# Transposes of the unit matrix in TensorE's waits during the set-up of a gated graph cell

## Chip, cores and metric

The kernel runs on one core of one Trainium2 chip. The metric is the device time of one execution in microseconds (us); the median of several runs is compared.

## The reference, cut to what matters

For each of 512 sessions of 50 items, a row of an embedding table of 12,501 x 128 is fetched for each item, and one step of a gated graph cell is taken on it, all in fp32:

```python
hidden = emb[items]                                            # 512 x 50 x 128
input_in  = A[:, :, :n] @ (hidden @ w_in.T + b_in) + b_iah     # n = 50
input_out = A[:, :, n:] @ (hidden @ w_out.T + b_out) + b_oah
gi = concatenate([input_in, input_out], 2) @ w_ih.T + b_ih     # 3 x 128 columns
gh = hidden @ w_hh.T + b_hh
resetgate = sigmoid(i_r + h_r)
inputgate = sigmoid(i_i + h_i)
newgate = tanh(i_n + resetgate * h_n)
return newgate + inputgate * (hidden - newgate)
```

## The kernel before

The 512 sessions are taken in 64 chunks of 8 (400 columns: 8 sessions x 50 items); two chunks share one load of A. The loop over the chunks is the same code for all, four chunks to a round, with the first four and the last four written out. Every engine has its own list of instructions, in the order written, and semaphores tie the lists together.

In a chunk TensorE first forms A's products with the gathered rows (`aggregate`, L637, sixteen passes of 150 columns over 64 rows, into ps_uh, which also turns the rows over), and then the gates (`gate`, L652). The weights of input and of A's two directions are multiplied with each other once, ahead of the loop, so that a gate is a sum of products of 128 x 128 weights with 400 columns. Each fp32 product is made of three products of fp32r halves (hi with hi, lo with hi, hi with lo), so hn takes 3 passes, r and z 9 each and in 6. `add_rows` (L659) adds the biases times the row sums of A, from v_rows. The aggregate of a chunk runs within the step of the chunk before it, between the row-sum passes.

The set-up ahead of the loop is what the diff touches. On TensorE, in order:

1. a wait for the unit matrix `ident` (made by GpSimd, L277 and L279), then for the item numbers; four transposes of these (L601) into ps_uh, from which VectorE makes the gathers' indices idx_all (L425); GpSimd then issues the gathers of the embedding rows h_nat (L298), four for each chunk
2. a wait for the weights' loads (`weights_in`); nine transposes of weight blocks (L608 to L610) into ps_r, ps_z and ps_hn, which ScalarE copies out as w_ihT (L318, L319)
3. a wait for these copies; the two products of weights (L664, L665), two passes of 384 columns each, which ScalarE and VectorE then split into C_hi and C_lo
4. `aggregate(0, 0, 0, 0)`: waits for the gathered rows of the first chunk and for AT, A transposed by VectorE (L486) after its row sums (L457)
5. `row_sum_rows()`: six passes of 384 columns into ps_in (L617, L619), copied out by ScalarE (v_hi, L363) and made into v_rows by VectorE (L538 to L542, which ends with the signal `setup_done`)
6. the first chunk's gates; its row-sum passes wait for `setup_done`

ps_in is written by nothing ahead of L617 and read by nothing ahead of L363. VectorE's list goes on after v_rows with the row sums of the second load of A (L457), its transpose, and then the first chunk's t (L557), hT_lo (L524) and u_lo (L533) of the second chunk.

Of the kernel before, what the change touches and what calls it, by code (L numbers as in the profile page):

```python
# [21 lines left out]
def gnn_cell_kernel(nc, A, items, emb, w_in, b_in, w_out, b_out, w_ih, w_hh, b_ih, b_hh, b_iah, b_oah, out):  # L22
# [9 lines left out]
    V, H = emb.shape  # L32
# [30 lines left out]
    with ctx:  # L63
        def sb(name, shape, dt=fp32):
            return ctx.enter_context(nc.sbuf_tensor(name, shape, dt))

        def bank(name):
            return ctx.enter_context(nc.psum_tensor(name, [128, BANK], fp32))
# [8 lines left out]
        ident = sb("ident", [128, 128])  # L77
# [54 lines left out]
        ps_in = bank("ps_in")  # L132
# [61 lines left out]
        def chunks(eng, step):  # L194

            for j in range(RING):
                step(j, 0, j)
            with eng.Fori(1, NCH // RING - 1) as m:
                for j in range(RING):
                    step(RING * m + j, m, j)  # L200
            for j in range(RING):
                step(NCH - RING + j, NCH // RING - 1, j)

        def number(c):
            return isinstance(c, int)

        def store_square(eng, k, hq):

            rows = out_pairs[bass.ds(k, 1), hq, :, :, :].rearrange("k t tb h -> (k t) tb h")
            eng.dma_start(rows, oT[hq * SQ:hq * SQ + SQ, :, :]).then_inc(out_stored, 16)  # L210

        def load_direction(eng, k, at_pair, d):

            for s in range(2):
                for q in range(2):
                    at = s * HALF + q * SQ
                    eng.dma_start(A_sq[at_pair][at:at + PART, d, :, 0:PART],
                                  A_squares[bass.ds(k, 1), s, q, :, :, d, :].rearrange("k i n j -> (k i) n j"))\
                       .then_inc(A_loaded[at_pair], 16)
# [4 lines left out]
        @block.sync  # L224
        def _(sp):
            sp.dma_start(items_sb[:, :], items_rows).then_inc(items_in, 16)

            def load_A(k, at_pair):
                for s in range(2):
                    for q in range(2):  # L230
                        at = s * HALF + q * SQ
                        for d in range(2):
                            sp.dma_start(A_sq[at_pair][at:at + PART, d, :, 0:PART],
                                         A_squares[bass.ds(k, 1), s, q, :, :, d, :].rearrange("k i n j -> (k i) n j"))\
                              .then_inc(A_loaded[at_pair], 16)

            sp.wait_ge(A_zeroed[0], 1)
            load_direction(sp, 0, 0, 0)

            def load_column(at, b):  # L240
                with nc.allow_non_contiguous_dma(reason="a bias, once, a feature on each partition"):
                    sp.dma_start(at, b.rearrange("(g p) -> p g", p=128)).then_inc(biases_in, 16)

            for n, b in enumerate((b_in, b_out, b_iah, b_oah)):
                load_column(b_sb[:, n:n + 1], b)
            sp.wait_ge(rows_zeroed, 1)
            sp.dma_start(bg_rows[0:1, :], b_ih.rearrange("(o k) -> o k", o=1)).then_inc(biases_in, 16)
            sp.dma_start(bg_rows[1:2, 0:2 * H], b_hh[0:2 * H].rearrange("(o k) -> o k", o=1)).then_inc(biases_in, 16)
            load_column(bhn_sb[:, 0:1], b_hh[2 * H:3 * H])
            sp.wait_ge(A_zeroed[1], 1)  # L250
            load_A(1, 1)

            def store(k):

                sp.wait_ge(outT_done, k + 1)
                for hq in range(4):
                    store_square(sp, k, hq)

            def step(c, m, j):
                k, par = 2 * m + j // 2, j % 2  # L260

                if par == 0 and not (number(c) and c + 4 >= NCH):
                    sp.wait_ge(AT_made, k + 1)
                    load_A(k + 2, j // 2)
                if par == 0 and not (number(c) and c < 2):
                    store(k - 1)

            chunks(sp, step)
            sp.wait_ge(outT_done, NP)
            for hq in range(2):  # L270
                store_square(sp, NP - 1, hq)
            sp.wait_ge(out_stored, 64 * (NCH // 2))
# [321 lines left out]

        @block.tensor
        def _(pe):
            pe.wait_ge(ident_made, 2)

            pe.wait_ge(items_step, 4)
            for g in range(CTILES):  # L600
# [1 line left out]
                                    ident[:, :])  # L602
            last.then_inc(items_transposed, 1)

            pe.wait_ge(weights_in, 64)
            for g in range(G):
                at = slice(g * H, g * H + H)
# [5 lines left out]
            def row_sum_rows():  # L613

                pe.wait_ge(b_rows_made, 1)
                for d in range(2):
                    pe.matmul(ps_in[:, 0:G * H], b_rows[:, d, :], w_ihT[:, d, :], start=d == 0, stop=False)  # L617
                pe.wait_ge(ones_step, 2)
                pe.matmul(ps_in[:, 0:G * H], ones_rows[:, :], bg_rows[:, :], start=False, stop=True).then_inc(rows_done, 1)  # L619

            def aggregate(c, k, m, j):

                pe.wait_ge(h_loaded[j], 16 * CTILES * (m + 1))
                pe.wait_ge(AT_made, k + 1)
                if not (number(c) and c < 1):
                    pe.wait_ge(u_lo_made, c)
                    pe.wait_ge(hT_copied, c)
                else:
                    pe.wait_ge(idx_made, 4)
                if number(c) and c < 3:  # L630
                    pe.wait_ge(unit_put, k + 1)
                for g in range(CTILES):
                    for s in range(2):
                        rows = slice(s * HALF, s * HALF + HALF)
                        uh = ps_uh[:, 2 * s + g // 2, 0:3 * P2].rearrange("p (d g b i) -> p g d b i", d=3, g=2, b=2)
                        at = 2 * (j % 2 * CTILES + g)
                        last = pe.matmul(uh[:, g % 2], h_nat[j][rows, g, :], AT[j // 2][rows, :, at:at + 2, 0:PART],  # L637
                                         start=True, stop=True)
                last.then_inc(agg_done, 1)
# [20 lines left out]
                                 rs_bd[j // 2][rows, j % 2 * CT // 2:j % 2 * CT // 2 + CT // 2], start=start, stop=stop, skip_group_check=True)  # L660


            pe.wait_ge(w_ihT_copied, 1)
            pe.matmul(ps_r[:, 0:G * H], w_in_sb[:, :], w_ihT[:, 0, :], start=True, stop=True)  # L664
            pe.matmul(ps_z[:, 0:G * H], w_out_sb[:, :], w_ihT[:, 1, :], start=True, stop=True).then_inc(C_done, 1)  # L665
            aggregate(0, 0, 0, 0)
            row_sum_rows()

# [61 lines left out]
```

## Time and profile before

| | |
|---|---|
| median of 3 runs | 456.01 us (455.74 to 456.51) |
| profiled execution | 458.45 us, span 456.7 us |
| TensorE busy | 439.9 us, 96% of the span |
| VectorE, ScalarE, GpSimd busy | 376.2, 207.9, 260.0 us |

The span goes from the first to the last instruction in the trace, and the execution's time has some 1.7 us around it. Times in the rows count from the start of the span. PE is TensorE's matmuls, PEld its weight loads (which overlap PE), DVE VectorE, ACT ScalarE, POOL GpSimd. A fp32 matmul stands in the trace as two passes, a transpose and a matmul of fp32r operands as one. The ends of matmuls are modelled: passes of one stream overlap in the rows, and it is the starts that give the pace.

### The profile page before, as it was taken

The page shows a single profiled execution, that of the slowest core. Times are in us where ns is not written, and L with a number is a line of the kernel's source. Part 1 is how long each engine was busy: PE and PEld are TensorE (multiplying, and loading weights), DVE is VectorE, ACT ScalarE, POOL GpSimd, SP SyncE. Part 2 cuts the span into 40 slices and gives each one's busy share as a digit, 9 for nine tenths or more (in the row PEclk, how much of TensorE's full clock was granted, in tenths as well). Part 3 has the DMA queues.
Part 4 walks back from the last instruction along what each step waited for, and adds up shares of the span by engine and source line. Part 5 has one row for each costly group of instructions (what it writes and reads, how often), then busy time and mean ns, then how long its engine had stood idle before and what let it go on. Part 6 is the DMA issues. An engine that isn't in the chain of part 4 may idle for free.

```text
span 456.7 us, 10590 instructions
## 1 busy us (share of the span) xinstructions
PE 439.9 (96%) x3159; PEld 410.2 (90%) x3159; DVE 376.2 (82%) x644; ACT 207.9 (46%) x424; POOL 260.0 (57%) x266
## 2 busy tenths in 40 slices
PE   3899999999999999999999999999999999999993
PEld 2499999999999999999999999999999999999992
DVE  6569888888988888898888889888888988888873
ACT  2335444544544454455445445544544554454441
POOL 5777766655655665665566556556655665664000
PEclk9999999999999999999999999999999999999997
DMA  5552665554565555555655545555554465555115
GB/s 109 76 80 50 96 96 88 89 87 76 77 94 86 92 87 88 74 83 84 95 88 90 86 77 80 90 89 88 89 86 77 78 94 89 87 88 88 20 19 72
DMA packets 218289, 37.49 MB, mean 82 GB/s; under 512 B 213538, under 2 KB 215204, under 8 KB 218276
## 3 DMA queue, kind: packets, MB, share of 16 engines
q1 hardware_dynamic: 205744, 23.10, 37.6%
q0 software_dynamic: 8192, 13.15, 14.3%
q10 hardware_dynamic: 4340, 1.09, 1.1%
q8 instruction: 5, 0.08, 0.1%
q14 instruction: 8, 0.07, 0.0%
HBM read 27.85 MB, written 13.11 MB: 90 GB/s over the span
## 4 chain that ended last, share of the span: by engine, by line
PE 95%; DMA 1%; DVE 1%; issue 1%; POOL 0%; ACT 0%; POOLq 0%; DVEq 0%
PE ps_r L652 23%; PE ps_z L652 23%; PE ps_in L652 18%; PE ps_uh L637 14%; PE ps_hn L652 8%; PE ps_r L659 5%; PE ps_in L659 2%; PE ps_z L659 1%; DMA h_nat<-in_L_rec_emb_dram,idx_all 1%; PE ps_in L617 1%; DMA items_sb<-in_r_items_dram 1%; PE ps_in L619 0%; DVE idx_all L425 0%; POOL h_nat L298 0%; PE ps_uh L601 0%
## 5 line engine op out<-in xcount | busy, mean ns | idle before, releaser
L298 POOL DMA_INDIRECT h_nat<-in_L_rec_emb_dram,idx_all x256 | 257.5, 1006 | 158.0 <-PE ps_uh L637 88.2
L373 ACT ACTIVATE r_sb<-ps_r 128x400 f32<-128x400 f32 x64 | 32.3, 505 | 193.8 <-PE ps_r L659 193.8
L637 PE MATMUL ps_uh<-AT,h_nat 64*128 64x150 f32 x1024 | 84.9, 291 | 1.6 <-DMA h_nat<-in_L_rec_emb_dram,idx_all 1.6
L637 PEld LDWEIGHTS ps_uh<-AT,h_nat 64*128 64x128 f32 x1024 | 75.9, 187 | 2.7 <-DMA h_nat<-in_L_rec_emb_dram,idx_all 2.7
L557 DVE SCALAR_TENSOR_TENSOR t_sb<-ps_hn,bhn_sb,r_sb 128x400 f32<-128x400 f32 x64 | 39.4, 616 | 45.5 <-ACT r_sb L373 45.5
L533 DVE TENSOR_TENSOR u_lo<-ps_uh,u_hi 128x800 fp32r<-128x800 f32 x64 | 62.7, 980 | 0.1
L352 ACT ACTIVATE u_hi<-ps_uh 128x800 fp32r<-128x800 f32 x64 | 54.8, 857 | 0.0
L652 PE MATMUL ps_in<-u_hi,C_hi 128*128 128x400 f32 x128 | 50.9, 398 | 0.0
L382 ACT ACTIVATE n_sb<-p_sb 128x400 f32<-128x400 f32 x64 | 34.5, 539 | 30.9 <-DVE p_sb L564 30.9
L524 DVE TENSOR_TENSOR hT_lo<-hT,hT_hi 128x400 fp32r<-128x400 f32 x64 | 36.8, 576 | 13.8 <-ACT hT L343 12.4
L659 PE MATMUL ps_z<-rs_bd,v_rows 64*128 64x200 f32 x128 | 45.4, 355 | 0.0
L659 PE MATMUL ps_r<-rs_bd,v_rows 64*128 64x200 f32 x128 | 45.4, 354 | 0.0
L486 DVE STREAM_TRANSPOSE AT<-A_sq 128x1024 f32<-128x1024 f32 x32 | 39.9, 1245 | 6.1 <-DVE A_sq L477 5.9
L652 PE MATMUL ps_r<-u_hi,C_hi 128*128 128x400 f32 x128 | 44.5, 348 | 0.0
L652 PE MATMUL ps_in<-u_hi,C_lo 128*128 128x400 f32 x128 | 44.2, 345 | 0.0
L652 PE MATMUL ps_r<-u_hi,C_lo 128*128 128x400 f32 x128 | 44.1, 345 | 0.0
L652 PE MATMUL ps_in<-u_lo,C_hi 128*128 128x400 f32 x128 | 44.1, 345 | 0.0
L652 PE MATMUL ps_z<-u_hi,C_lo 128*128 128x400 f32 x128 | 44.1, 344 | 0.0
L652 PE MATMUL ps_r<-u_lo,C_hi 128*128 128x400 f32 x128 | 44.0, 344 | 0.0
L652 PE MATMUL ps_z<-u_lo,C_hi 128*128 128x400 f32 x128 | 44.0, 344 | 0.0
L652 PE MATMUL ps_z<-u_hi,C_hi 128*128 128x400 f32 x128 | 43.9, 343 | 0.0
L659 PEld LDWEIGHTS ps_r<-rs_bd,v_rows 64*128 64x128 f32 x128 | 23.5, 184 | 16.9 <-issue 16.9
(98 smaller groups left out, 984.3 us busy)
## 6 DMA issues: line engine op xcount, KB each, us to landing
out_dram<-oT SPq DMA_DIRECT2D x126, 100.0 KB
A_sq<-in_r_A_dram SPq DMA_DIRECT2D x252, 39.1 KB
h_nat<-in_L_rec_emb_dram,idx_all POOLq DMA_INDIRECT x256, 3.2
w_ih_sb<-in_L_rec_w_ih_dram ACTq DMA_DIRECT2D x1, 384.0 KB, 3.5
out_dram<-oT ACTq DMA_DIRECT2D x2, 100.0 KB
w_hh_sb<-in_L_rec_w_hh_dram ACTq DMA_DIRECT2D x1, 192.0 KB, 4.2
A_sq<-in_r_A_dram ACTq DMA_DIRECT2D x4, 39.1 KB
items_sb<-in_r_items_dram SPq DMA_DIRECT2D x1, 100.0 KB, 2.5
```

What stands on the lines that cost most here:

```text
L298: pool.indirect_dma_start(out=h_nat[j][:, t, :], out_offset=None, in_=emb, in_offset=bass.IndirectOffsetOnAxis(ap=idx_all[:, at:at + 1], a ...
L352: act.activation(dst, src, ACT.Copy).then_inc(u_hi_made, 1)
L373: act.activation(r_sb[par][:, :], ps_r[:, 0:CT], ACT.Sigmoid).then_inc(r_made, 1)
L382: act.activation(n_sb[par][:, :], p_sb[par][:, :], ACT.Tanh).then_inc(n_made, 1)
L486: dve.transpose(AT[at_pair][:, 0:2, :, :].rearrange("p d n i -> p (d n i)"), A_sq[at_pair][:].rearrange("p d n j -> p (d n j)")).then_inc( ...
L524: dve.tensor_tensor(hT_lo[par][:, :], hT[par][:, :], hT_hi[par][:, :].bitcast(fp32), ALU.subtract)\
L533: dve.tensor_tensor(dst, src, hi, ALU.subtract).then_inc(u_lo_made, 1)
L557: dve.scalar_tensor_tensor(out=t_sb[par][:, :], in0=ps_hn[:, 0:CT], scalar=bhn_sb[:, 0:1], in1=r_sb[par][:, :], op0=ALU.add, op1=ALU.mult) ...
L617: pe.matmul(ps_in[:, 0:G * H], b_rows[:, d, :], w_ihT[:, d, :], start=d == 0, stop=False)
L637: last = pe.matmul(uh[:, g % 2], h_nat[j][rows, g, :], AT[j // 2][rows, :, at:at + 2, 0:PART], start=True, stop=True)
L652: last = pe.matmul(psum[:, 0:CT], w, x, start=first and n == 0, stop=ends and n == len(products) - 1, skip_group_check=True)
L659: return pe.matmul(psum[:, s * CT // 2:s * CT // 2 + CT // 2], v_rows[rows, g * H:g * H + H], rs_bd[j // 2][rows, j % 2 * CT // 2:j % 2 * ...
```

## The change

A helper on TensorE's list, `keep_busy(n)`, issues n transposes of the unit matrix with the unit matrix, 128 x 128 fp32, into the first 128 columns of ps_in. It is called at four places of the set-up, with 12, 5, 10 and 14: ahead of the waits for the item numbers, for the weights, for w_ihT's copy, and for the first aggregate. The transposes have no signal of their own and wait for nothing but their place in the list.

```diff
         def _(pe):
+            def keep_busy(n):
+                for _ in range(n):
+                    pe.transpose(ps_in[:, 0:H], ident[:, :], ident[:, :])
+
             pe.wait_ge(ident_made, 2)
+            keep_busy(12)
 
             pe.wait_ge(items_step, 4)
...
             last.then_inc(items_transposed, 1)
 
+            keep_busy(5)
             pe.wait_ge(weights_in, 64)
...
+            keep_busy(10)
             pe.wait_ge(w_ihT_copied, 1)
             pe.matmul(ps_r[:, 0:G * H], w_in_sb[:, :], w_ihT[:, 0, :], start=True, stop=True)
             pe.matmul(ps_z[:, 0:G * H], w_out_sb[:, :], w_ihT[:, 1, :], start=True, stop=True).then_inc(C_done, 1)
+            keep_busy(14)
             aggregate(0, 0, 0, 0)
             row_sum_rows()
```

## Rows read from the trace of the kernel before

**Rows 1.** The page: busy time of each engine, its share, instructions.
```profile
PE 439.9 (96%) x3159; PEld 410.2 (90%) x3159; DVE 376.2 (82%) x644; ACT 207.9 (46%) x424; POOL 260.0 (57%) x266
```

**Rows 2.** A stretch: us, busy time by engine, granted clock, DMA share, GB/s.
```profile
21.78:24.94 3.16, 3.16 (x10) 3.13 (x10) 2.46 (x4) 0.49 (x1) 2.55 (x3) 1.00 0.54 82
```

**Rows 3.** Timeline of TensorE, set-up: start, us, instruction [idle before].
```profile
4.60 1.09 PE L601 MATMUL ps_uh<-ident,items_f 128*128 128x128 f32 x4 [4.60 <-DVE items_f L416]
6.57 0.48 PE L608 MATMUL ps_r<-ident,w_ih_sb 128*128 128x128 f32 x1 [0.88 <-DMA w_hh_sb<-in_L_rec_w_hh_dram]
6.84 0.42 PE L609 MATMUL ps_z<-ident,w_ih_sb 128*128 128x128 f32 x1
...
8.33 0.42 PE L610 MATMUL ps_hn<-ident,w_hh_sb 128*128 128x128 f32 x1
10.52 1.65 PE L664 MATMUL ps_r<-w_ihT,w_in_sb 128*128 128x384 f32 x2 [1.77 <-ACT w_ihT L319]
11.96 1.49 PE L665 MATMUL ps_z<-w_ihT,w_out_sb 128*128 128x384 f32 x2
15.05 2.37 PE L637 MATMUL ps_uh<-AT,h_nat 64*128 64x150 f32 x16 [1.60 <-DMA h_nat<-in_L_rec_emb_dram,idx_all]
17.35 2.93 PE L617 MATMUL ps_in<-w_ihT,b_rows 128*128 128x384 f32 x4
20.21 1.64 PE L619 MATMUL ps_in<-bg_rows,ones_rows 2*128 2x384 f32 x2
21.78 0.70 PE L652 MATMUL ps_hn<-hT_hi,C_hi 128*128 128x400 f32 x1
```

**Rows 4.** Timeline of TensorE, first chunk.
```profile
24.28 0.54 PE L652 MATMUL ps_r<-u_hi,C_lo 128*128 128x400 f32 x1
24.62 0.49 PE L652 MATMUL ps_r<-u_lo,C_hi 128*128 128x400 f32 x1
24.94 0.34 PE L652 MATMUL ps_r<-u_hi,C_hi 128*128 128x400 f32 x1
25.12 0.34 PE L652 MATMUL ps_r<-u_hi,C_lo 128*128 128x400 f32 x1
...
25.58 0.36 PE L659 MATMUL ps_r<-rs_bd,v_rows 64*128 64x200 f32 x1
```

**Rows 5.** Timeline of TensorE, second chunk.
```profile
29.96 0.34 PE L652 MATMUL ps_hn<-hT_hi,C_hi 128*128 128x400 f32 x1
...
32.23 0.36 PE L659 MATMUL ps_r<-rs_bd,v_rows 64*128 64x200 f32 x1
...
32.43 1.20 PE L637 MATMUL ps_uh<-AT,h_nat 64*128 64x150 f32 x15
...
33.46 0.29 PE L637 MATMUL ps_uh<-AT,h_nat 64*128 64x150 f32 x1
```

**Rows 6.** Timeline of the other engines during the set-up.
```profile
1.20 0.28 POOL L279 TENSOR_SCALAR_AFFINE_SELECT ident<-ident 128x128 f32<-128x128 f32 x1 [0.24 <-POOL ident L277]
...
11.13 13.09 SPq L233 DMA_DIRECT2D A_sq<-in_r_A_dram  x14
...
13.71 1.25 DVE L486 STREAM_TRANSPOSE AT<-A_sq 128x1024 f32<-128x1024 f32 x1
...
16.35 1.00 POOL L298 DMA_INDIRECT h_nat<-in_L_rec_emb_dram,idx_all  x1 [0.30 <-issue]
...
23.46 0.62 DVE L542 SCALAR_TENSOR_TENSOR v_rows<-v_hi,hi_rows,v_mask 128x384 fp32r<-128x384 f32 x1
...
24.00 0.98 DVE L457 TENSOR_REDUCE rs<-A_sq 128x32 f32<-128x800 f32 x1
```

**Rows 7.** Timeline of VectorE after the set-up.
```profile
25.47 1.25 DVE L486 STREAM_TRANSPOSE AT<-A_sq 128x1024 f32<-128x1024 f32 x1
27.76 0.63 DVE L557 SCALAR_TENSOR_TENSOR t_sb<-ps_hn,bhn_sb,r_sb 128x400 f32<-128x400 f32 x1 [1.04 <-ACT r_sb L373]
```

**Rows 8.** Tile h_nat, 5 to 32 us: the gathers' landing.
```profile
DMA to landing us min/median/max: 3.0/3.3/3.4
```

## The prediction

> **What bounds the kernel now.** I read four views: the page's engine line, TensorE's timeline in order of time, the granted clock of a stretch, and last the other engines' timelines around each wait of TensorE. The page says that TensorE is busy 96% of the span [rows 1], so from the first chunk to the last it sets the end, and the other engines matter only where TensorE waits for them. Its timeline gives the pace: a chunk of the loop lasts 6.65 us, from one chunk's first row-sum pass at 25.58 to the next one's at 32.23 [rows 4, 5]. Nothing that the diff touches lies in the loop. The change is all ahead of 15.05 us, and the question is what it does to the stretch from there to the first steady chunk.
>
> In TensorE's timeline the reader is to see two paces. The 400-column passes of the first chunk start 0.33 us apart up to 24.62 and 0.18 us apart from 24.94 on [rows 4], and the next chunk keeps that: its twelve passes from 29.96 take 2.27 us [rows 5]. 400 columns in 0.333 us are 1.2 GHz, so the engine runs at the lower of its two levels until about 24.9 and at 2.4 GHz after it. The granted-clock column reads 1.00 from 21.78 to 24.94 all the same [rows 2]; the starts contradict it, and I go by the starts. So the whole set-up runs at half clock. The transposes of 128 columns, nine from 6.57 to 8.33, start 0.213 us apart [rows 3], (8.33 - 6.84)/7 of the last eight; that is two cycles a column at 1.2 GHz, and the 384-column passes (0.72 us each: 2.86 us from 17.35 to 20.21 for four) cost about the same per column.
>
> What did the engine do before the clock rose? It had waits up to 4.60, from 5.69 to 6.57, from 8.75 to 10.52 and from 13.45 to 15.05 (by the modelled ends of its passes), and from 15.05 to 24.94 it had none [rows 3, 4]: the rise came after 9.9 us without a wait.
>
> **What the change adds.** 41 transposes of 128 columns in four groups, each of them a weight load and a pass, on TensorE's queue alone, with no wait and no signal. Nothing is removed. They write ps_in, which nobody reads until L617 starts a new sum in it. Cost at the lower clock, 0.213 us each:
>
> - Twelve from 1.5 us (the unit matrix is ready at 1.48 [rows 6]): 2.6 us, until about 4.2. TensorE would wait until 4.60 for the items, so this is hidden by 0.4 us. Were that cover gone, the index conversion and the gathers behind it would be late; but AT ends at 13.71 + 1.25 = 14.96 [rows 6], and the aggregate starts at 15.05.
> - Five from about 5.5: 1.07 us, until 6.57; the weights arrive at 6.57 [rows 3]. Cost 0 to 0.1.
> - Ten from 8.54: 2.13 us, until 10.67, where L664 started at 10.52 [rows 3]. It is late by 0.15 at the lower clock and by nothing at the higher one. ScalarE's split of the products moves by as much and has room: its next work is released by AT at 14.96.
> - Fourteen after L665. Its passes end at 11.96 + 1.43 = 13.39; at the lower clock the dummies then run from 13.54 to 16.52, 1.47 us beyond the old start of the aggregate. At the higher clock L665 ends near 12.0 and they take 1.5 us (half of 3.0), or 3.0 if their pace did not follow the clock: ready by 15.05 either way. The aggregate itself can't start before 15.0, since AT, made by VectorE from A's load, ends at 14.96.
>
> **What a clock that is up at 15.05 would give back.** Three pieces. (1) The aggregate took 15.05 to 17.35, 2.30 us [rows 3]; sixteen passes in the loop take 32.43 to 33.46 and one more step of 0.07, 1.10 us [rows 5]. Saved: 1.20. (2) The six 384-column passes took 17.35 to 21.78, 4.43 us. No row shows them at the higher clock. The 400-column pass went from 0.333 to 0.182, a ratio of 0.55, the aggregate to 0.48: 2.42 or 2.12 us, saved 2.01 or 2.31. I take 2.01, since these too are passes over 128 rows. (3) From the first hn pass to the first row-sum pass 21.78 to 25.58, 3.80 us; in the loop 29.96 to 32.23, 2.27 us [rows 3 to 5]. Saved: 1.53. Sum: 4.74 us, with the other end 5.04.
>
> What is late next? The row-sum passes wait for v_rows, which ended at 23.46 + 0.62 = 24.08 [rows 6], 2.30 us after the first hn pass; that chain is ScalarE's and VectorE's and doesn't shrink. TensorE would be there 2.27 us after hn: a new wait of some 0.1 us. VectorE after it has 2.64 us of work up to the end of the second transpose of A (24.08 to 25.47 + 1.25 = 26.72), then t at 27.76 [rows 7]: t starts at 20.87 + 2.64 = 23.5, 0.5 later than 27.76 - 4.74, and TensorE asks for it at 29.96 - 4.74 = 25.2. Covered. The second chunk's gathers, the last issued at 16.35 [rows 6], land 3.3 us later at 19.7 [rows 8]; TensorE asks right behind the first row-sum passes, at 25.58 - 4.74 = 20.8 [rows 4]. Covered by 1.1. So 4.74 - 0.1 = 4.65 us.
>
> **Does the clock rise earlier? Here I choose.** In the rows the dummies look like the work that stood before the rise: same two cycles a column, all 128 rows. In the changed kernel the engine goes on from 1.5 us with a pause of 0.4 at most; counted from 4.60, it has had as much unbroken work behind it by 15.05 as it had in the old kernel at its rise (10.4 against 9.9 us). That speaks for a rise before the aggregate. Against it: of the 9.9 us only the last 3.1 were the single-cycle 400-column passes, and the 6.7 us of two-cycle passes ahead of them [rows 3] did not bring the rise. 2.3 us of them used 64 rows a pass and 1.6 us only 2, and no row tells which part of the work mattered. I take the rise before 15.05 as the likelier, not by much.
>
> The Trainium skill speaks against the change: "TensorE: Matmul & The Clock Gate", Part 4 (PE-mode transpose), says that transposes don't count as TensorE activity the way matmuls do, and that the clock doesn't go up on them. No row of before decides it: its longest run of transposes alone, 2.2 us, ended without a rise. By that rule the result is the first rival's.
>
> **Rivals.**
> 1. *The dummies don't raise the clock (slower).* Place: the fourteen, 1.47 us in front of the aggregate. From 15.05 to 25.58 TensorE has no wait that could take this up, so with the rise at the same point of the work it is +1.47: 457.5. If the rise came later by another stretch as long as the 3.16 us of the first hn and r passes, 0.45 of that more [rows 2]: +2.9, 458.9. For it: the 6.7 us of two-cycle passes without a rise. It decides if the clock is still low at about 23.8: 16.52 + d + 0.55 (10.53 - d) = 25.58 gives d = 7.3 us of work at the lower clock, where 10.53 is the stretch from 15.05 to 25.58 and 0.55 is (10.53 - 4.74)/10.53.
> 2. *The rise stays where it was in time (about the same).* At 24.94 the 1.47 us of delayed work would run at the higher clock, in 0.55 of the time: +0.8, 456.8. So the change would do nothing but cost a little.
> 3. *The rise comes late, among the 384-column passes (part of the gain).* With the aggregate at 16.52 and the rise at 18.4, 1.9 us are done and 8.6 take 4.7: 23.1, a gain of 2.4; with the rise at 21.5, 5.0 are done and 5.5 take 3.0: 24.5, a gain of 1.0. So 453.6 to 455.0.
> 4. *VectorE takes the gain away (part of it).* Its row sums of the second pair of A ran at 24.00 without an idle time [rows 6], so that load was in by then; how much earlier is in no row. If it came at 24.0 only, t and the next hT_lo would stay where they were and most of the 4.65 would go: 1 us left, 455. Its eight transfers are the first of fourteen issued in 13.09 us from 11.13 [rows 6], so by 18.6; with 3 us to land, an estimate from the gathers' [rows 8], it is in by about 21.6, up to 0.8 late against 20.8. VectorE's covers above (1 us for t) hold that, and I give this little.
>
> **How the numbers follow.** Full gain 0.52: the profiled execution took 458.45 with a span of 456.7, so it would take 453.8; that execution lies 2.44 above the median of the runs, and the median of 456.01 becomes 451.4. Its own range is 450.8 to 452.0 (the bounds 4.5 to 5.04, and the spread of the runs). Rivals 3 and 4 together 0.10, rival 2 0.08, rival 1 0.30. Faster by over 0.2% (0.9 us, about what a measurement of this kernel can tell): 0.62; within it: 0.08; slower: 0.30. The range goes from 450.9 to 458.0: it holds the full gain, the parts, rival 2 and most of rival 1.
>
> **What the profile would show.** Right: 128-column transposes that start 0.11 us apart somewhere before 13 us; the 384-column passes of L664 or at the latest L617 about 0.4 us apart; the aggregate still at 15.05 and about 1.1 us long; the first hn pass near 18.6, the first row-sum pass near 20.9, and from there each chunk at 6.66. Wrong: dummies 0.22 apart to the last, the aggregate near 16.6, and 400-column passes that still start 0.33 us apart. A start of the aggregate at 15.05 with hn later than 19 would point at a partial rise, and idle time of VectorE ahead of L457 near 21 at rival 4.

## The result, and the profile after

The changed kernel takes 453.89 us (median of 15 runs, 453.62 to 454.61), the kernel before 456.06 us (15 runs, 453.31 to 458.41): a ratio of 0.9955 with a 95% interval of 0.9933 to 0.9977, so faster by 2.2 us or 0.45%. Forecast were 4.65 us. The two spreads say as much as the medians: the kernel before varies by 5.1 us from one execution to the next, the changed one by 1.0, and the best runs of before are as short as the changed kernel's.

The profiled execution of the changed kernel took 453.73 us with a span of 451.9; that of before had 458.45 and 456.7. Between these two the difference is 4.7 us, the size that was forecast. TensorE's timeline of the changed kernel, set-up and start of the first chunk (it answers to rows 3 and 4; the added lines shift the numbers, so that L601 are the dummies, L645 is the aggregate, L625 and L627 are the six 384-column passes, L660 the gates and L667 the row-sum passes, which were L637, L617, L619, L652 and L659):

```profile
1.53 2.83 PE L601 MATMUL ps_in<-ident 128*128 128x128 f32 x12 [1.53 <-POOL ident L279]
4.45 1.12 PE L608 MATMUL ps_uh<-ident,items_f 128*128 128x128 f32 x4
5.36 1.27 PE L601 MATMUL ps_in<-ident 128*128 128x128 f32 x5
6.42 0.35 PE L616 MATMUL ps_r<-ident,w_ih_sb 128*128 128x128 f32 x1
6.61 0.27 PE L617 MATMUL ps_z<-ident,w_ih_sb 128*128 128x128 f32 x1
6.71 0.27 PE L618 MATMUL ps_hn<-ident,w_hh_sb 128*128 128x128 f32 x1
...
7.48 1.25 PE L601 MATMUL ps_in<-ident 128*128 128x128 f32 x10
10.17 0.91 PE L673 MATMUL ps_r<-w_ihT,w_in_sb 128*128 128x384 f32 x2 [1.44 <-ACT w_ihT L319]
10.92 0.81 PE L674 MATMUL ps_z<-w_ihT,w_out_sb 128*128 128x384 f32 x2
11.57 1.69 PE L601 MATMUL ps_in<-ident 128*128 128x128 f32 x14
14.60 1.29 PE L645 MATMUL ps_uh<-AT,h_nat 64*128 64x150 f32 x16 [1.34 <-DMA h_nat<-in_L_rec_emb_dram,idx_all]
15.82 1.56 PE L625 MATMUL ps_in<-w_ihT,b_rows 128*128 128x384 f32 x4
17.31 0.91 PE L627 MATMUL ps_in<-bg_rows,ones_rows 2*128 2x384 f32 x2
18.14 0.45 PE L660 MATMUL ps_hn<-hT_hi,C_hi 128*128 128x400 f32 x1
...
20.67 0.36 PE L667 MATMUL ps_r<-rs_bd,v_rows 64*128 64x200 f32 x1
```

The reader is to see the pace. The twelve dummies take 2.83 us, the ten 1.25: the weights' transposes between them start 0.19 us apart at first and 0.10 to 0.12 from 6.61 on [rows 3: 0.213]. So the clock is at its higher level from about 6.6 us, and stays there: products at 10.17 and 10.92, 0.75 us apart instead of 1.44; the aggregate 1.22 us (to 15.82) instead of 2.30; the six 384-column passes 2.32 us (to 18.14) instead of 4.43. The first row-sum pass is at 20.67 [rows 4: 25.58]; what is left of the span behind it, 431.2 us, is what it was before (456.7 - 25.58 = 431.1).

The other engines around it, in the timeline of the changed kernel (rows 6 and 7 are those of before):

```profile
13.25 1.25 DVE L486 STREAM_TRANSPOSE AT<-A_sq 128x1024 f32<-128x1024 f32 x1
...
20.00 0.62 DVE L542 SCALAR_TENSOR_TENSOR v_rows<-v_hi,hi_rows,v_mask 128x384 fp32r<-128x384 f32 x1
...
20.73 0.98 DVE L457 TENSOR_REDUCE rs<-A_sq 128x32 f32<-128x800 f32 x1
...
23.46 0.59 DVE L557 SCALAR_TENSOR_TENSOR t_sb<-ps_hn,bhn_sb,r_sb 128x400 f32<-128x400 f32 x1
```

AT ends at 14.50 and the aggregate starts 0.10 us later; v_rows ends at 20.62 and the row-sum passes start 0.05 us later. In this execution these two are what TensorE waits for. The first of them can be the gathered rows instead: in the run with the last two groups below, AT ended at 14.07 and the aggregate began at 14.65, behind the landing of h_nat.

### The profile page after: what moved, and what is told of

The parts are those of the page before. It is cut to its first block, busy times and chain, and to the rows that moved or that the text cites. A ratio compares the mean times of both kernels' runs of the same rounds, so it can differ in the third digit from the quotient of the medians.

```text
span 451.9 us, 10671 instructions
## 1 busy us (share of the span) xinstructions
PE 439.5 (97%) x3200; PEld 412.4 (91%) x3200; DVE 375.9 (83%) x644; ACT 207.8 (46%) x424; POOL 259.8 (57%) x266
## 4 chain that ended last, share of the span: by engine, by line
PE 95%; DVE 1%; DMA 1%; issue 1%; POOL 0%; ACT 0%; POOLq 0%; DVEq 0%
PE ps_z L660 23%; PE ps_r L660 23%; PE ps_in L660 18%; PE ps_uh L645 14%; PE ps_hn L660 8%; PE ps_r L667 5%; PE ps_in L667 2%; PE ps_z L667 1%; DMA h_nat<-in_L_rec_emb_dram,idx_all 1%; DMA items_sb<-in_r_items_dram 1%; PE ps_in L625 0%; POOL h_nat L298 0%; DVE idx_all L425 0%; PE ps_uh L608 0%; DVE oT L494 0%
## 5 line engine op out<-in xcount | busy, mean ns | idle before, releaser
L645 PE MATMUL ps_uh<-AT,h_nat 64*128 64x150 f32 x1024 | 83.8, 289 | 1.3 <-DMA h_nat<-in_L_rec_emb_dram,idx_all 1.3
L645 PEld LDWEIGHTS ps_uh<-AT,h_nat 64*128 64x128 f32 x1024 | 74.9, 186 | 1.5 <-DMA h_nat<-in_L_rec_emb_dram,idx_all 1.5
L660 PE MATMUL ps_in<-u_hi,C_hi 128*128 128x400 f32 x128 | 51.0, 398 | 0.0
L667 PE MATMUL ps_z<-rs_bd,v_rows 64*128 64x200 f32 x128 | 45.5, 355 | 0.0
L667 PE MATMUL ps_r<-rs_bd,v_rows 64*128 64x200 f32 x128 | 45.4, 355 | 0.1
L660 PE MATMUL ps_r<-u_hi,C_hi 128*128 128x400 f32 x128 | 44.4, 347 | 0.0
L660 PE MATMUL ps_in<-u_hi,C_lo 128*128 128x400 f32 x128 | 44.2, 345 | 0.0
L660 PE MATMUL ps_in<-u_lo,C_hi 128*128 128x400 f32 x128 | 44.1, 345 | 0.0
L660 PE MATMUL ps_z<-u_hi,C_lo 128*128 128x400 f32 x128 | 44.1, 345 | 0.0
L660 PE MATMUL ps_z<-u_lo,C_hi 128*128 128x400 f32 x128 | 44.0, 344 | 0.0
L660 PE MATMUL ps_r<-u_hi,C_lo 128*128 128x400 f32 x128 | 44.0, 344 | 0.0
L660 PE MATMUL ps_r<-u_lo,C_hi 128*128 128x400 f32 x128 | 43.9, 343 | 0.0
L660 PE MATMUL ps_z<-u_hi,C_hi 128*128 128x400 f32 x128 | 43.9, 343 | 0.0
L667 PEld LDWEIGHTS ps_r<-rs_bd,v_rows 64*128 64x128 f32 x128 | 23.5, 184 | 17.0 <-issue 16.6
```

The source lines that it names most:

```text
L660: last = pe.matmul(psum[:, 0:CT], w, x, start=first and n == 0, stop=ends and n == len(products) - 1, skip_group_check=True)
L667: return pe.matmul(psum[:, s * CT // 2:s * CT // 2 + CT // 2], v_rows[rows, g * H:g * H + H], rs_bd[j // 2][rows, j % 2 * CT // 2:j % 2 * ...
```

## The experiments

Two theories to begin with. A: in the kernel before the clock rises at another point of the set-up in each execution, and the one profiled was among the latest. B: it always rises near 24.9 us, and the changed kernel loses some 2.6 of its 4.7 us elsewhere. A third came with the later profiles, C: something else than the clock, such as the loads, spreads the times.

**The kernel before, five more executions.** No edit. The first was also timed.

> The kernel before, unchanged. Theory A (the clock's rise falls at another point of the set-up from one execution to the next, and the execution profiled first was a late one): single times spread over 453 to 458.5 us, median near 456; this profile shows the pace change of TensorE somewhere between 10 and 25 us, and its time is 453.5 us plus what the set-up lost, with the stretch from the first row-sum pass to the end 431.1 us again. Theory B (the rise is always near 24.9, and the changed kernel loses some 2.6 us of its 4.7 elsewhere): the pace changes near 24.9 us again and the time is 458 us.

> The kernel before, unchanged, for a further profile. Theory A: the pace of TensorE changes at another time than 24.9 us, and the first row-sum pass moves by about 0.45 of that difference. Theory B: pace change at 24.9 us, first row-sum pass at 25.6 us.

> The kernel before, unchanged, in search of an execution of 453.5 to 454 us, of which it had several. Theory A: such an execution shows the clock up before 15 us and still up through the 384-column passes behind the aggregate, and its first row-sum pass near 20.7 us as in the changed kernel; one of 455 to 456 us shows the rise between 17 and 20 us or a rise that was lost again; one of 458 us a rise near 25 us. Theory C (something else than the clock spreads the times, such as the loads): the start of the aggregate or the stretch behind the first row-sum pass differs instead.

> As the run before it: the kernel before, unchanged, one more execution. Theory A: time = 431.1 us + the first row-sum pass's start + 1.8 us within 0.2 us. Theory C: off by more than that.

> As the two runs before it: the kernel before, unchanged, one more execution. Theory A: time = 431.1 us + the first row-sum pass's start + 1.8 us within 0.2 us. Theory C: off by more than that.

Measured: the first gave a median of 455.85 us (453.89 to 458.32, 12 runs; 1.001, 0.9984 to 1.0036 against before). The six profiled executions of before, and the changed kernel's, in the order of the row-sum pass:

| execution | clock at the higher level from (by the paces) | first row-sum pass, us | time, us | pass + 431.1 + 1.8 |
|---|---|---|---|---|
| changed kernel | 6.6, ahead of the products | 20.67 | 453.73 | 453.6 |
| before, sixth | the wait ahead of the aggregate | 21.15 | 454.26 | 454.1 |
| before, third | within the four passes of L617 | 22.39 | 455.39 | 455.3 |
| before, fourth | near the end of L617 | 22.93 | 455.92 | 455.8 |
| before, again | near the end of L617 | 22.96 | 455.92 | 455.9 |
| before, fifth | near the end of L617 | 23.21 | 456.22 | 456.1 |
| before, first | 24.9, in the r passes | 25.58 | 458.45 | 458.5 |

In the last column 431.1 us is the span behind the row-sum pass and 1.8 us the time around the span, both from the first execution.

TensorE's timeline of the sixth:

```profile
10.93 1.65 PE L664 MATMUL ps_r<-w_ihT,w_in_sb 128*128 128x384 f32 x2 [2.01 <-ACT w_ihT L319]
12.37 1.49 PE L665 MATMUL ps_z<-w_ihT,w_out_sb 128*128 128x384 f32 x2
15.20 1.29 PE L637 MATMUL ps_uh<-AT,h_nat 64*128 64x150 f32 x16 [1.35 <-DMA h_nat<-in_L_rec_emb_dram,idx_all]
16.43 1.56 PE L617 MATMUL ps_in<-w_ihT,b_rows 128*128 128x384 f32 x4
...
21.15 0.36 PE L659 MATMUL ps_r<-rs_bd,v_rows 64*128 64x200 f32 x1
```

and of the third:

```profile
14.93 2.37 PE L637 MATMUL ps_uh<-AT,h_nat 64*128 64x150 f32 x16 [1.67 <-DMA h_nat<-in_L_rec_emb_dram,idx_all]
17.23 2.00 PE L617 MATMUL ps_in<-w_ihT,b_rows 128*128 128x384 f32 x4
19.16 0.91 PE L619 MATMUL ps_in<-bg_rows,ones_rows 2*128 2x384 f32 x2
...
22.39 0.36 PE L659 MATMUL ps_r<-rs_bd,v_rows 64*128 64x200 f32 x1
```

The same code: in the sixth execution the products are still 1.44 us apart and the aggregate already takes 1.23; in the third the aggregate takes 2.30 and the pace changes within L617 (1.93 us to the next row, between 1.5 and 2.9). The last column of the table meets the time within about 0.2 us in every row, so behind the first row-sum pass no execution gains or loses more than that. Theory A stands. B falls. C is left with half a microsecond: the start of the aggregate lies between 14.66 and 15.20 over all executions of before, and the stretch behind the row-sum pass differs by 0.2. None of the five met the extremes of the timed runs: an execution of before of 453.3 to 453.9 us was not caught in a profile. For the long ones there is one number more, the mean granted clock of each execution timed beside these experiments. It does not count the time ahead of the first rise (0.994 for the execution of 458.45 us, which was at the lower level until 24.9) but does count a clock that is lost later. The executions of before of 457.9 us and more have 0.994 to 0.996, as its shortest have (0.994 or 0.995): their clock rose late, it was not lost again. Of 70 only three, of 455.2 to 455.7 us, have less (0.987 and 0.991).

**The first two groups alone.**

```diff
-            keep_busy(10)
...
-            keep_busy(14)
```

> Of the change only the groups of 12 and 5 transposes, ahead of the items and of the weights. If these raise the clock and the later waits of 3 us don't lower it: as the changed kernel, 453.9 us, spread under 1 us. If the later two groups are needed to hold it: the clock falls in the wait ahead of the first product or of the aggregate, 384-column passes 0.72 us apart, 455 to 458 us.

Measured: 455.45 us (453.67 to 459.46, 12 runs), 1.0011 (0.998 to 1.0041) against before: no gain at all. Its stretches (columns as in rows 2; L645 and L625 as in the changed kernel) and rows of its timeline, both of an execution of 455.15 us:

```profile
14.57:15.79 1.22, 1.22 (x17) 1.06 (x17) 1.19 (x7) 0.47 (x1) 0.92 (x2) 0.99 0.59 94
15.79:18.64 2.85, 2.85 (x6) 1.17 (x4) 2.03 (x4) 1.63 (x3) 2.11 (x3) 0.50 0.53 74
18.64:19.72 1.08, 1.08 (x3) 0.50 (x2) 0.00 (x0) 0.00 (x0) 0.91 (x1) 0.76 0.57 92
19.72:22.12 2.40, 2.40 (x14) 2.13 (x13) 1.69 (x4) 0.49 (x1) 1.79 (x3) 1.00 0.43 69
```

```profile
7.33 0.27 PE L618 MATMUL ps_hn<-ident,w_hh_sb 128*128 128x128 f32 x1
10.07 0.91 PE L672 MATMUL ps_r<-w_ihT,w_in_sb 128*128 128x384 f32 x2 [2.46 <-ACT w_ihT L319]
10.82 0.81 PE L673 MATMUL ps_z<-w_ihT,w_out_sb 128*128 128x384 f32 x2
14.57 1.29 PE L645 MATMUL ps_uh<-AT,h_nat 64*128 64x150 f32 x16 [2.94 <-DMA h_nat<-in_L_rec_emb_dram,idx_all]
15.79 2.92 PE L625 MATMUL ps_in<-w_ihT,b_rows 128*128 128x384 f32 x4
```

The clock was up for the products and the aggregate, and lost behind the waits of 2.46 and 2.94 us: granted 0.50 through L625, back to 1.00 by 19.72. This was the second outcome on record. Raising the clock early is worth nothing if it is lost again behind the waits that follow. The granted-clock column shows this fall, unlike the low stretch ahead of the first rise in rows 2, where it reads 1.00.

**The last two groups alone.**

```diff
-            keep_busy(12)
...
-            keep_busy(5)
```

> Of the change only the groups of 10 and 14, ahead of the first products and of the aggregate. If the early groups do the work, the clock is low as long as in the kernel before and the 14 delay the aggregate by up to 1.5 us in executions where it is: 455 to 458 us, spread of some us. If unbroken work from 6.5 on is enough, the clock is up before the aggregate: 453.9 to 454.5 us.

Measured: 453.88 us (453.59 to 454.17, 12 runs), 0.9957 (0.9935 to 0.998) against before: all of the gain, and the narrowest spread of all kernels, which is the second outcome on record. Its timeline (L643 is the aggregate):

```profile
8.01 0.42 PE L616 MATMUL ps_hn<-ident,w_hh_sb 128*128 128x128 f32 x1
8.22 2.34 PE L601 MATMUL ps_in<-ident 128*128 128x128 f32 x10
10.36 0.91 PE L671 MATMUL ps_r<-w_ihT,w_in_sb 128*128 128x384 f32 x2
11.11 0.81 PE L672 MATMUL ps_z<-w_ihT,w_out_sb 128*128 128x384 f32 x2
11.75 1.69 PE L601 MATMUL ps_in<-ident 128*128 128x128 f32 x14
14.65 1.29 PE L643 MATMUL ps_uh<-AT,h_nat 64*128 64x150 f32 x16 [1.21 <-DMA h_nat<-in_L_rec_emb_dram,idx_all]
```

The ten dummies run at the lower pace (0.21 us each), the products behind them at the higher one.

**One of the last two, and all but the fourteen.** Edits to the changed kernel, the first:

```diff
-            keep_busy(12)
...
-            keep_busy(5)
...
-            keep_busy(10)
```

the second:

```diff
-            keep_busy(12)
...
-            keep_busy(5)
...
-            keep_busy(14)
```

the third:

```diff
-            keep_busy(14)
             aggregate(0, 0, 0, 0)
```

> Of the change only the 14 ahead of the first aggregate. If the fill of that one wait decides (the engine then works unbroken from 10.2 us on): the clock is up before or within the aggregate in nearly every execution, 453.9 to 454.8 us; where the clock is still low the 14 end up to 1.5 us beyond the old start of the aggregate, and that shows in the profile as dummies 0.21 us apart. If the wait ahead of the first products must be filled too: 454.5 to 457 us, spread of 2 us or more.

> Of the change only the 10 ahead of the first products. If what matters is unbroken work from 6.2 to 13 us and the clock holds through the wait of 1.6 to 3 us ahead of the aggregate: 453.9 us. If the clock falls or doesn't rise because of that wait, as with the first two groups alone: 455 to 456 us with a spread of some us.

> The groups of 12, 5 and 10, without the 14. The clock is up at 6.5 us as in the changed kernel; then TensorE has waits of some 1.5 us ahead of the first products and 3 us ahead of the aggregate. If the last wait is where the clock is lost: 455 to 456 us with a spread of some us and 384-column passes 0.72 us apart behind the aggregate in some profiles. If it was lost in the wait of 2.5 us ahead of the products in the run with the first two groups: 453.9 us.

| kernel | groups | median, us (12 runs) | spread | ratio to before, interval |
|---|---|---|---|---|
| fourteen alone | 14 | 454.54 | 453.59 to 455.6 | 0.9983, 0.9966 to 1.0 |
| ten alone | 10 | 455.53 | 453.56 to 458.52 | 1.0002, 0.998 to 1.0024 |
| all but fourteen | 12, 5, 10 | 455.41 | 453.61 to 458.24 | 0.9999, 0.997 to 1.0028 |

The fourteen alone cut the spread to 2.0 us and give 0.17% at the edge of the interval, less than half of the whole; their median lies where the two outcomes on record overlap (up to 454.8, from 454.5), and the spread of 2 us is that of the second, by which the wait ahead of the products must be filled too. Its profiled execution (454.18 us):

```profile
10.13 1.65 PE L670 MATMUL ps_r<-w_ihT,w_in_sb 128*128 128x384 f32 x2 [1.12 <-ACT w_ihT L319]
11.57 1.49 PE L671 MATMUL ps_z<-w_ihT,w_out_sb 128*128 128x384 f32 x2
12.85 2.09 PE L601 MATMUL ps_in<-ident 128*128 128x128 f32 x14
15.23 1.29 PE L643 MATMUL ps_uh<-AT,h_nat 64*128 64x150 f32 x16 [0.29 <-DMA h_nat<-in_L_rec_emb_dram,idx_all]
```

Fourteen dummies in 2.09 us are neither 3.2 us (13 x 0.213 + 0.42) nor the 1.69 us of the changed kernel: the clock rose while they ran, and they were through 0.29 us ahead of the aggregate. The ten alone gain nothing, the second outcome on record for them. The aggregate of their profiled execution (456.97 us), and its stretches:

```profile
14.97 1.29 PE L643 MATMUL ps_uh<-AT,h_nat 64*128 64x150 f32 x16 [2.71 <-DMA h_nat<-in_L_rec_emb_dram,idx_all]
```

```profile
14.97:16.20 1.23, 1.23 (x17) 1.07 (x17) 1.23 (x3) 0.00 (x1) 1.00 (x1) 1.00 0.61 88
16.20:18.71 2.51, 2.51 (x6) 0.97 (x5) 1.48 (x3) 1.63 (x3) 1.92 (x2) 0.58 0.52 77
18.71:20.29 1.58, 1.58 (x4) 0.50 (x3) 0.26 (x1) 0.00 (x0) 1.08 (x2) 0.50 0.50 78
20.29:24.08 3.79, 3.79 (x14) 3.50 (x14) 2.99 (x7) 0.49 (x1) 3.07 (x3) 0.59 0.47 76
```

The clock was up for the aggregate, behind a wait of 2.71 us, then lost within L623 (L617 of before) and regained only in the gate passes: by the granted shares it was at the lower level for 2.1 + 1.6 + 3.1 us, all of it work without a wait. The third kernel's profiled execution kept the clock (453.61 us, products 0.75 us apart, row-sum pass at 20.60), although it waited 2.90 us ahead of the aggregate; other executions of it took up to 458.24. These had the clock and lost it: the mean granted clock is 0.994 or 0.995 in the five executions of up to 454.27 us and 0.983 to 0.992 in the seven of 455.29 and more. From 0.994 to 0.983 are 0.011 of some 456 us, which at half clock make 10 us at the lower level behind a first rise. The ten alone part in the same way (0.993 to 0.995 up to 454.15 us, 0.983 to 0.992 from 455.27 on). The fourteen alone do not: 0.994 to 0.996 in all twelve, so their long executions kept the clock once they had it; what is left for these is a late rise, as in the kernel before, and no profile of them shows it. Of the two outcomes on record for the third kernel, the first came. That it was the last wait behind which its long executions lost the clock is argued from the fourteen dummies that it lacks and from the profiles of the first two groups and of the ten; no profile of the third kernel itself shows a loss.

## Why the prediction was wrong, point by point

- *Does the clock rise earlier?* Right in its outcome, the choice that was made with least confidence, but not for the reason given. The choice was argued from 10.4 us of work by 15.05 against 9.9 us ahead of the old rise; the clock rose near 6.6 us, some 5 us after the first dummy at 1.53. Nor did the "pause of 0.4 at most" hold: at the higher clock the dummies take half the time, and waits of 1.44 us ahead of the products and 1.34 us ahead of the aggregate remained, through which the clock was kept. The "two-cycle passes" counted against the choice take in the aggregate, whose sixteen passes of 150 columns took 0.144 us each (2.30/16), 1.15 cycles a column at 1.2 GHz. Up to the rise TensorE had run nothing but transposes, 21 of them and the first of the weights'. So the Trainium skill's rule ("TensorE: Matmul & The Clock Gate", Part 4, PE-mode transpose), that the clock doesn't go up on transposes, is contradicted by this trace for fp32 transposes of 128 columns: 0.22 us apart (twelve in 2.83 us), then 0.11. Rival 1 falls with it, and so do rivals 2 and 3, with their late rise.
- *What a clock that is up would give back.* Right in sum against the execution it was worked out from. From the aggregate to the first row-sum pass 6.07 us were measured (20.67 - 14.60); 10.53 - 4.65 = 5.88 were forecast. The aggregate took 1.22 (1.10 forecast), the 384-column passes 2.32 (2.42), hn to row sums 2.53 (2.37): v_rows came 2.48 us after the first hn pass and TensorE waited some 0.1 us for it (0.40 us from the start of its last r pass, at 20.27, to the first row-sum pass; 0.27 in the loop). So the stretch gave back 10.53 - 6.07 = 4.46 us. The aggregate itself started 0.45 us earlier than in rows 3, with AT; other executions of before differ by as much. Time of that pair: 458.45 to 453.73, 4.72 us against 4.65; that the two are so close is in part luck, since the 0.45 us were not forecast and 0.2 us were lost behind the first row-sum pass.
- *What is late next, VectorE and the gathers.* Right: t at 23.46 (23.5), the second chunk's first hn pass at 25.17 (25.2), only 0.1 us from the end of v_rows at 20.62 to L457 at 20.73. Rival 4 falls.
- *Where the dummies' cost lies.* Right for the twelve and the five (the items' transposes at 4.45, the weights' at 6.42). But the fourteen, priced as the change's risk, are the group that the gain hangs on, and the twelve and the five, taken as the start of the run that raises the clock, can be left out: 453.88 without them, 455.41 without the fourteen. With the fourteen alone it is 454.54, so the ten are needed too. In the profile of the last two groups TensorE worked without a wait from 6.25 us on, and the clock was up for the products at 10.36.
- *How the numbers follow.* Here it failed. The step was "that execution lies 2.44 above the median of the runs, and the median of 456.01 becomes 451.4": the whole 4.65 us was taken off the median, as if every execution of before had its rise at 24.9. The 2.44 us were not an offset of the measurement; they were part of the very time that the change removes. The median execution of before has its rise near the end of L617 and its first row-sum pass near 23 us (455.9 us), so it can lose only about 2.3 us; 2.2 were measured. Taken rightly, the term was in hand: the changed execution's own time, 458.45 - 4.65 = 453.8, was the forecast for every run of the changed kernel, because with the clock up ahead of 15 us little is left that varies. The range held 453.9, but not for a reason that was right: the full gain had 450.8 to 452.0, and 453.9 stood there for rival 3, the late rise, which did not come. The size of the move was wrong, 4.65 us against 2.2.
- *Why the rise moves.* In six executions of the same code the rise came anywhere from before 15.2 to 24.9 us. The Trainium skill ("TensorE: Matmul & The Clock Gate", Part 1, What's actually happening) says that the point of the rise isn't tied to the kernel's start and differs from run to run, by half a microsecond either way. The six executions agree that it differs, but by far more. I did not weigh it, and read one execution's 9.9 us of unbroken work as if it were the kernel's. What decides within one execution when the clock rises or falls was not settled by these runs.

## What to carry to other kernels

Before a saving in one profiled execution is taken off a median, ask whether that execution's own distance from the median is part of the saving; where a clock's rise moves from execution to execution, the forecast is the time with the clock up, not the old median less the largest loss. Two or three more profiles of the unchanged kernel would have shown it. When filling waits to keep TensorE's clock, begin with the wait just ahead of the long work: here that group alone gave less than half, with the one before it everything, and raising the clock early without holding it gave nothing. The mean granted clock of each execution tells a clock that was lost from one that came late.

## What was not expected of the hardware

- The clock can be lost while TensorE is already working again: with the first two groups alone the aggregate ran at the higher pace for 1.22 us behind a wait of 2.94 us, and only then the granted clock went to 0.50. With the ten alone it was the same behind a wait of 2.71 us (1.00 for the aggregate's 1.23 us, then 0.58 and 0.50).
- fp32 transposes of 128 columns started 0.109 us apart at the higher clock (ten in 1.25 us, the last of which lasts 0.27: 0.98/9) against 0.213 at the lower: their pace follows the clock, as that of the 384-column passes does (0.72 to 0.37).
- A wait of 2.9 us ahead of the aggregate kept the clock in one execution (453.61 us) and lost it in another (455.15 us, first two groups alone).
